# A decoder layer on eight cores: maxima of the inner attention from 32-row bands of the queries, in four banks, and written orders for three engines

### Which function is being tuned?

```python
def _msa(x, w_qkv, w_proj):
    b, n, d = x.shape
    qkv = (x @ w_qkv).reshape(b, n, 3, H, DK)
    q = qkv[:, :, 0].transpose(0, 2, 1, 3)
    k = qkv[:, :, 1].transpose(0, 2, 1, 3)
    v = qkv[:, :, 2].transpose(0, 2, 1, 3)
    attn = jnp.einsum('bhnd,bhmd->bhnm', q, k) * (1.0 / np.sqrt(DK))
    attn = jax.nn.softmax(attn, axis=-1)
    y = jnp.einsum('bhnm,bhmd->bhnd', attn, v)
    y = y.transpose(0, 2, 1, 3).reshape(b, n, d)
    return y @ w_proj
...
    x = x + _msa(_layernorm(x, ln1_w, ln1_b), w_qkv, w_proj)
    x = x + _moe_mlp(_layernorm(x, ln2_w, ln2_b), gate_w, gate_b, w1, w2)
    return x
x = x + _L0_attn_ref(_layernorm(x, axis=-1), L0_attn_Wq, L0_attn_Wk, L0_attn_Wv, L0_attn_Wo)
x = x + _L0_xattn_ref(_layernorm(x, axis=-1), ctx_768, mask_BxS2_bk0, L0_xattn_W_q, L0_xattn_W_k, L0_xattn_W_v, L0_xattn_W_o, L0_xattn_b_o)
x = x + _L0_ffn_ref(_layernorm(x, axis=-1), L0_ffn_ln1_w, L0_ffn_ln1_b, L0_ffn_w_qkv, L0_ffn_w_proj, L0_ffn_ln2_w, L0_ffn_ln2_b, L0_ffn_gate_w, L0_ffn_gate_b, L0_ffn_w1, L0_ffn_w2)
```

### Which lines change?

The maxima's products no longer read the padded 128-row blocks: each head's product takes the 32 rows of its band from the packed queries (`qparts`) and from the keys, and two heads are made in one step. They go to four banks (`MAXB` and `MISC`) instead of two. The keys' four projections go to `MISC` and the two score banks, so that two of them no longer wait for a bank; the first two scores wait for the key parts that read those banks. `qparts` moves from `onorm` to `xlo`. The shared list of steps is replaced by three written lists, one for each engine: the values' product stands behind the first pair of maxima, the maxima of the first two groups stand ahead of the first score, and score, output and maxima steps alternate one by one.

```diff
--- before.py
+++ after.py
@@ -193,23 +193,19 @@
 
 
 
-def inner_plan():
-    plan = [("keys", 0), ("keys", 1), ("round", 0), ("block", 0), ("parts", 0), ("block", 1), ("block", 2), ("block", 3), ("values", 0)]
-    plan += [("max", 0), ("max", 1), ("keys", 2), ("round", 1), ("max", 2), ("max", 3), ("round", 2), ("parts", 1), ("rows", 0),
-             ("max", 4), ("max", 5)]
-    ahead = {0: [("parts", 2)], 2: [("keys", 3), ("round", 3)], 4: [("parts", 3)]}
-    for i in range(0, MH, 2):
-        plan += ahead.get(i, [])
-        plan += [("max", n) for n in (i + 6, i + 7) if n < MH]
-        if i % QT == 2 and i + 2 < MH:
-            plan.append(("rows", i // QT + 1))
-        plan += [("score", i), ("score", i + 1)]
-        if i >= 2:
-            plan += [("out", i - 2), ("out", i - 1)]
-    return plan + [("out", MH - 2), ("out", MH - 1)]
-
-
-INNER = inner_plan()
+INNER_PE = """keys0 keys1 keys2 pair00 values0 keys3 pair01 pair10 pair11 rows0 score0 score1 pair20 score2 out0 score3 rows1
+    pair21 out1 out2 score4 pair30 score5 out3 rows2 pair31 score6 out4 score7 out5 score8 out6 score9 rows3 out7 score10 out8
+    score11 out9 score12 out10 score13 out11 score14 out12 score15 out13 out14 out15"""
+INNER_DVE = """parts0 block1 max0 max1 parts1 max2 max3 parts2 parts3 max4 max5 max6 max7 max8 max9 max10 max11 max12 max13 max14 max15"""
+INNER_ACT = """round0 round1 block0 round2 block2 round3 block3 values0 rows0 score0 score1 score2 score3 rows1 score4 score5 rows2 score6
+    score7 score8 score9 rows3 score10 score11 score12 score13 score14 score15"""
+
+
+def inner_steps(text):
+    for word in text.split():
+        kind = word.rstrip("0123456789")
+        yield kind, word[len(kind):]
+
 
 
 def decoder_kernel(nc, x, mask, first_w, rest_w, cos_sin, w_v, wo_att, aux_q, aux_k, prep_w, prep_ctx, bo_x, ln_cols, w_msa, w_mv, w_proj, split_cols, gate_w, gate_b, expert_id, w1, w2, out):
@@ -295,7 +291,7 @@
         gateb, eid = sb("gateb", [P, E]), sb("eid", [P, E])
         lg = sb("lg", [P, 4, E])
         lgm = sb("lgm", [P, 2])
-        qparts = onorm[:, 0].bitcast(F32R)
+        qparts = xlo[:]
         diag = rden[:].bitcast(BF16).rearrange("p (e q) -> p e q", e=E)
         idnb, onesb = sb("idnb", [P, P], BF16), sb("onesb", [P, P], BF16)
         xm = rope_s[:, 0:2].rearrange("p a l -> p (a l)").rearrange("p (e q) -> p e q", e=E)
@@ -363,6 +359,12 @@
         def early_bank(i, turned):
 
             return STB[turned] if i == 1 else OUTB
+
+        def key_bank(g):
+            return (MISC + STB)[g]
+
+        def max_bank(j):
+            return (MAXB + MISC)[j]
 
         def score_bank(g, t):
             return MAXB[t - 2] if g == MG - 1 and t >= 2 else STB[t % 2]
@@ -724,19 +726,18 @@
 
 
             def keys_of(g):
-                if g >= 2:
-                    pe.wait_ge(m_kd, g - 1)
-                nc.tensor.matmul(MISC[g % 2][:], wm[:, g, 1], xnT[:], start=True, stop=True).then_inc(m_k, 1)
-
-            def max_scores(n):
-                g, j = n // 4, n % 4
-                if g == 0:
-                    pe.wait_ge(m_qd[j], 1)
-                if j == 0:
-                    pe.wait_ge(m_kd, g + 1)
-                if n >= 2:
-                    pe.wait_ge(m_mx, n - 1)
-                nc.tensor.matmul(MAXB[n % 2][:], qblk[:, g, j], mk[:, g], start=True, stop=True).then_inc(m_sq, 1)
+                nc.tensor.matmul(key_bank(g)[:], wm[:, g, 1], xnT[:], start=True, stop=True).then_inc(m_k, 1)
+
+            def max_pair(g, half):
+                if (g, half) == (0, 0):
+                    pe.wait_ge(m_qs, 1)
+                pe.wait_ge(m_kd, max(g + 1, 2 * half))
+                if g >= 1:
+                    pe.wait_ge(m_mx, 4 * (g - 1) + 2 * half + 2)
+                for j in (2 * half, 2 * half + 1):
+                    rows = slice(32 * j, 32 * j + 32)
+                    ins = nc.tensor.matmul(max_bank(j)[:], qparts[rows, g * P:(g + 1) * P], mk[rows, g], start=True, stop=True)
+                    ins.then_inc(m_sq, 1)
 
             def max_rows(g):
                 pe.wait_ge(m_mx, 4 * g + 4)
@@ -749,6 +750,11 @@
             def scores(g, t):
                 if t == 0:
                     pe.wait_ge(m_mrow, g + 1)
+                if g == 0 and t == 0:
+                    for j in range(4):
+                        pe.wait_ge(m_qd[j], 1)
+                if g == 0 and t < 2:
+                    pe.wait_ge(m_kd, 3 + t)
                 if g == MG - 1 and t >= 2:
                     pe.wait_ge(m_mx, MH)
                 elif QT * g + t >= 2:
@@ -774,22 +780,25 @@
             ins.then_inc(m_q, 1)
             pe.wait_ge(f_xT1, 1)
             pe.wait_ge(x_res, 2)
-            keys_of(0)
-            keys_of(1)
-            for t in range(QT):
-                ins = nc.tensor.matmul(OUTB[:, t * P:(t + 1) * P], xnT[:, t * P:(t + 1) * P], wmv[:], start=True, stop=True)
-            ins.then_inc(m_v, 1)
-            for kind, i in INNER:
-                if kind == "keys" and i >= 2:
-                    keys_of(i)
-                elif kind == "max":
-                    max_scores(i)
+
+            def values():
+                for t in range(QT):
+                    ins = nc.tensor.matmul(OUTB[:, t * P:(t + 1) * P], xnT[:, t * P:(t + 1) * P], wmv[:], start=True, stop=True)
+                ins.then_inc(m_v, 1)
+
+            for kind, i in inner_steps(INNER_PE):
+                if kind == "keys":
+                    keys_of(int(i))
+                elif kind == "values":
+                    values()
+                elif kind == "pair":
+                    max_pair(int(i[0]), int(i[1]))
                 elif kind == "rows":
-                    max_rows(i)
+                    max_rows(int(i))
                 elif kind == "score":
-                    scores(i // QT, i % QT)
+                    scores(int(i) // QT, int(i) % QT)
                 elif kind == "out":
-                    outputs(i // QT, i % QT)
+                    outputs(int(i) // QT, int(i) % QT)
 
 
             pe.wait_ge(y_act, 1)
@@ -1060,25 +1069,25 @@
 
             def key_parts(g):
                 dve.wait_ge(m_kr, g + 1)
-                nc.vector.scalar_tensor_tensor(out=mk[:, g], in0=mround[:, g % 2], scalar=splitc[:, 1:2], in1=MISC[g % 2][:],
+                nc.vector.scalar_tensor_tensor(out=mk[:, g], in0=mround[:, g % 2], scalar=splitc[:, 1:2], in1=key_bank(g)[:],
                                                op0=ALU.mult, op1=ALU.add).then_inc(m_kd, 1)
 
             def maximum(n):
-                dve.wait_ge(m_sq, n + 1)
-                nc.vector.tensor_reduce(mmax[:, n:n + 1], MAXB[n % 2][:], AX.X, ALU.max, negate=True).then_inc(m_mx, 1)
+                dve.wait_ge(m_sq, n // 2 * 2 + 2)
+                nc.vector.tensor_reduce(mmax[:, n:n + 1], max_bank(n % 4)[:], AX.X, ALU.max, negate=True).then_inc(m_mx, 1)
 
             dve.wait_ge(m_qr, 1)
             nc.vector.scalar_tensor_tensor(out=qparts, in0=otsb[:, 1], scalar=splitc[:, 0:1], in1=ROWB[:],
                                            op0=ALU.mult, op1=ALU.add).then_inc(m_qs, 1)
             dve.wait_ge(m_zero, 1)
             dve.wait_ge(m_qs, 1)
-            for kind, i in INNER:
+            for kind, i in inner_steps(INNER_DVE):
                 if kind == "parts":
-                    key_parts(i)
-                elif kind == "block" and i == 1:
-                    query_block(nc.vector.tensor_copy, i)
+                    key_parts(int(i))
+                elif kind == "block":
+                    query_block(nc.vector.tensor_copy, int(i))
                 elif kind == "max":
-                    maximum(i)
+                    maximum(int(i))
 
             dve.wait_ge(y_pe, 1)
             turned = MISC[0][:].rearrange("p (h c) -> p h c", h=MH)
@@ -1310,14 +1319,15 @@
                 act.wait_ge(m_k, g + 1)
                 if g >= 2:
                     act.wait_ge(m_kd, g - 1)
-                nc.scalar.activation(mround[:, g % 2].bitcast(F32R), MISC[g % 2][:], ACT.Identity, bias=splitc[:, 2:3]).then_inc(m_kr, 1)
+                nc.scalar.activation(mround[:, g % 2].bitcast(F32R), key_bank(g)[:], ACT.Identity, bias=splitc[:, 2:3]).then_inc(m_kr, 1)
 
             act.wait_ge(m_q, 1)
             nc.scalar.copy(otsb[:, 1].bitcast(F32R), ROWB[:]).then_inc(m_qr, 1)
-            for kind, i in INNER:
+            for kind, i in inner_steps(INNER_ACT):
+                i = int(i)
                 if kind == "round":
                     rounded_keys(i)
-                elif kind == "block" and i != 1:
+                elif kind == "block":
                     if i == 0:
                         act.wait_ge(m_zero, 1)
                         act.wait_ge(m_qs, 1)
@@ -1329,6 +1339,7 @@
                                    OUTB[:].rearrange("p (n c) -> p n c", c=DK)).then_inc(m_vd, 1)
                 elif kind == "rows":
                     act.wait_ge(m_m, i + 1)
```

(1 more changed line is left out.)

### Where does the old version spend its time?

How to read it: one execution, slowest core, us unless ns; L and a number is a source line. 1 busy time by engine, 2 the same in 40 slices (tenths; PEclk the granted TensorE clock), 3 DMA queues, 4 the chain that set the end, 5 groups by cost and what they waited for, 6 DMA issues and landing times. The chain is left out here.

```text
span 200.0 us, 3283 instructions; the slowest of 8 cores (196.7 to 200.0 us)
## 1 busy us (share of the span) xinstructions
PE 183.6 (92%) x1184; PEld 122.2 (61%) x1184; DVE 130.5 (65%) x237; ACT 114.3 (57%) x208; POOL 105.9 (53%) x90
## 2 busy tenths in 40 slices
PE   7988689999999899999999999988999699988994
PEld 7856467745554655657466455375986256567974
DVE  1698859786988876949747431275866867216744
ACT  2399496796988566685546455292316547760030
POOL 7314757759675797676977574837021980003000
PEclk9999999999999999999999999999999969999999
DMA  4995063734233865673773000000000000000000
GB/s 75 269 249 132 2 157 70 192 68 98 54 117 108 193 155 141 176 185 100 186 123 105 1 3 3 0 2 0 3 0 3 0 0 0 3 0 3 0 0 13
DMA packets 10955, 14.95 MB, mean 75 GB/s; under 512 B 4187, under 2 KB 5467, under 8 KB 10908
## 3 DMA queue, kind: packets, MB, share of 16 engines
q1 hardware_dynamic: 10940, 14.75, 30.5%
HBM read 8.36 MB, written 0.07 MB: 42 GB/s over the span
## 5 line engine op out<-in xcount | busy, mean ns | idle before, releaser
L964 DVE TENSOR_REDUCE mneg<-bank 128x1 fp32r<-128x512 f32 x64 | 43.2, 686 | 20.3 <-PE bank L565 19.4
L1253 ACT ACTIVATE probs<-bank 128x512 f32<-128x512 f32 x64 | 37.9, 599 | 23.8 <-PE bank L598 23.1
L1395 POOL TENSOR_TENSOR psums<-psums,probs 128x512 f32<-128x512 f32 x32 | 45.2, 1413 | 8.7 <-ACT probs L1253 7.0
L565 PE MATMUL bank<-khaux,qaux 96*128 96x512 f32 x64 | 28.2, 448 | 5.0 <-DVE mneg L964 2.2
L605 PE MATMUL bank<-probs,vst 128*64 128x512 f32 x128 | 30.8, 604 | 0.0
L597 PE MATMUL bank<-qaux,khaux 97*128 97x512 f32 x64 | 28.6, 446 | 0.6 <-ACT probs L1253 0.5
L1395 POOL TENSOR_TENSOR psums<-probs 128x512 f32<-128x512 f32 x16 | 20.4, 1277 | 11.4 <-ACT probs L1253 11.4
L565 PEld LDWEIGHTS bank<-khaux,qaux 96*128 96x128 f32 x64 | 19.6, 309 | 11.2 <-DVE mneg L964 5.0
L598 PE MATMUL bank<-qfull,klohi 128*128 128x512 f32 x64 | 25.6, 399 | 0.0
L648 PE MATMUL bank<-onesb 128*128 128x128 bf16 x329 | 24.1, 235 | 1.4 <-DVE onesb L873 1.1
L648 PEld LDWEIGHTS bank<-onesb 128*128 128x128 bf16 x329 | 22.1, 107 | 2.9 <-DVE onesb L873 1.1
(11 more groups left out here) (201 smaller groups left out, 297.1 us busy)
## 6 DMA issues: line engine op xcount, KB each, us to landing
qfull<-qhi SPq DMA_DIRECT2D x16, 128.0 KB, 2.4
qfull<-qlo SPq DMA_DIRECT2D x16, 128.0 KB, 2.4
warena<-in_w SPq DMA_DIRECT2D x4, 512.0 KB, 3.9
w2s<-in_w SPq DMA_DIRECT2D x4, 512.0 KB, 4.6
qaux<-qhi SPq DMA_DIRECT2D x15, 128.0 KB, 2.3
cossin<-in_cos_sin SPq DMA_DIRECT2D x1, 512.0 KB, 7.0
warena<-in_rest_w SPq DMA_DIRECT2D x1, 512.0 KB, 8.1
prepw<-in_prep_w SPq DMA_DIRECT2D x1, 512.0 KB, 10.0
```

What stands on the lines that cost most here:

```text
L565: nc.tensor.matmul(MAXB[t % 2][:], qaux[0:MROW, u].rearrange("k (q t) -> k t q", t=QT)[:, t], khaux[0:MROW, g], start=True, stop=True).the ...
L964: nc.vector.tensor_reduce(mneg[:, n % 2, t:t + 1], MAXB[t % 2][:], AX.X, ALU.max, negate=True).then_inc(a_mx, 1)
L1253: nc.scalar.activation(probs[:, n % 4, t], STB[t % 2][:], ACT.Exp, scale=HD ** -0.5).then_inc(a_exp, 1)
L1395: ins = nc.gpsimd.tensor_tensor(sums, probs[:, n % 4, 0] if t == 1 else sums, probs[:, n % 4, t], ALU.add)
```

### How fast was the old version?

| | us |
|---|---|
| time before, median of 3 runs | 201.97 |
| lowest and highest | 201.94, 202.22 |
| the profiled execution's own time | 201.83 |
| its span, slowest core (core 0) | 200.0 |
| span of the fastest core (core 2) | 196.7 |
| busy on core 0: TensorE, VectorE, ScalarE, GpSimd | 183.6, 130.5, 114.3, 105.9 |

### What was expected?

The prediction took TensorE to bound the kernel where the change acts. Savings of 0.58 + 0.5 + 0.8, about 1.9 us, with the clock kept as it was, gave 200.1 us, range 198.4 to 201.8.

### What happened to the run time?

New time over old: 1.0502, so slower.

The changed kernel takes 212.38 us (median of 7 runs, 211.53 to 213.20) against 202.22 us for the kernel before (7 runs beside it, 201.94 to 203.21): a ratio of 1.0502, 95% interval 1.0471 to 1.0534. It is 10.2 us slower, where 1.9 us less was forecast. The slowest core's span is 210.2 us, before 200.0.

The account below looks back on a forecast made before the run.

Parts of the forecast that it names:

- open term: TensorE's granted clock around the first inner score: half speed at 161 us, full again from 165 us, kept as it is.
- strongest case against itself: Inner attention: TensorE less busy, half speed twice as long, up to 2 us more, bands not overlapping: 202.9 us; slower 0.14.
- The scores and outputs were taken as unchanged: Inner attention: the change leaves scores, outputs and exponentials as they are.
- The gain of 1.9 us: Inner attention on TensorE: sum of 0.58, 0.5 and 0.8 us, about 1.9 us less; faster by over 0.2% 0.76.
- The first, 0.58 us: Behind the first score: four pairs of maxima instead of five, taking 0.58 us off TensorE.
- The second, 0.5 us: Ahead of the first score: fourth key projection moved to where TensorE idles on VectorE, counted as 0.5 us.
- The third, 0.8 us: Four remaining pairs: overlapping 32-row bands cut each from 0.58 to about 0.3 us; 1.1 us possible, about 0.8 taken.
- The first score hardly moved: First inner score, at 161.17 us, hardly moves: second pair waits for key parts; first row product stands behind more maxima.
- escaping the old dip: Half-speed stretch from 161 us: were it up to 4 us long, escaping it would give up to 2 us more.

### Why was the prediction wrong?

The main cause is TensorE's clock. In the changed kernel every core is granted 0.50 of full speed (1.2 GHz) from about 161 us on, for 17 to 31 us, through most or all of the part behind the first inner score; before, one core of eight was at half speed there, for 3.4 us. With 42 fillers (small products whose results nobody reads) in TensorE's waits ahead of the first score, and the change otherwise whole, the clock stayed at 1.00 there on all cores and the kernel took 1.0012 times the kernel before (interval 0.9978 to 1.0045), where the changed kernel takes 1.0502 times. From the first score to the turn of the outputs (the first product behind the last output) it takes 25.0 to 25.2 us on five cores of the changed kernel and 22.0 to 24.8 on three, 15.9 us with the fillers, and 14.7 us before on the cores at full clock: about 9.2 us for the clock and 1.2 us for the order of steps. The slowest core of the kernel before was the one that dipped, with 15.9 us there. So between the slowest cores the stretch grew by 9.3 us; the way to the first score got 0.4 us shorter, and 1.1 us came behind the turn, over which half speed lasted. With 0.2 us at the start these are the measured 10.2.

*The failed step: the clock was kept as it was.* The prediction saw that TensorE idled from 157 us, was granted half speed at 161 us and recovered by 165 us; it put that aside as an open term and carried the same stretch over. The change made both sides of it worse. The clock falls on more cores: between the first key projection and the first score TensorE was idle 1.9 us on each of the eight cores before, and one fell; in the changed kernel it was idle 2.3 us, and all eight fell. The other runs have the same order: 2.3 to 2.6 us idle with narrow maxima alone in the old order, and 3.5 with the new orders and padded maxima, all eight cores fell; 0.3 us and less with fillers, none. Why just this one core fell before, with the same idle time as the seven others, stays open. And the clock comes back later. Narrow maxima alone in the old order cost a ratio of 1.0121, with half speed for 6.8 us; new orders with padded maxima cost 1.0209, with half speed for 3.4 to 6.8 us and a first score 2.2 us or more later. Both together make it last: 17 to 31 us, and 10 to 17 us once the scores and outputs go in twos (1.0268). The Trainium skill says, in "TensorE: Matmul & The Clock Gate", Part 1, that "the default state is throttled, and activity releases the throttle"; the trace agrees, as fillers whose results nobody reads held 1.00 where the same kernel without them fell to 0.50.

*The other side was named, and sized at 2 us.* The forecast's strongest case against itself was just this mechanism, thinner products and half speed for twice as long, at 202.9 us. The time is 212.4 us. It took the stretch at half speed to be 8 us at most, and the runs show that its length is not carried over from the old kernel. At half speed one score and one output take 1.31 us against 0.78 at full, and in that rhythm the clock did not return on the slowest core in the 14 us between its last maximum and its last output; on the two cores that fared best it returned after 17 us. Why just this mix keeps it down, by its gaps, its 32-column outputs or its narrow maxima, was not separated beyond these combinations of narrow or padded maxima with the old order, the new one and twos.

*The scores and outputs were taken as unchanged.* The forecast said that the change leaves them as they are. It regroups them from two and two to one and one, and at full clock that costs 1.2 us: 15.9 us behind the first score against 14.7. Put back in twos, with the clock held, it took 14.6 us. A single score holds TensorE for 0.43 us until the output behind it starts, two scores together for 0.61 to 0.66 us. The Trainium skill, "TensorEngine Tiling (Array Packing)", Key Properties, says that changing the tiling mode drains the engine; the runs agree in so far as a whole-array score and a 32-column output in turn cost 0.78 us a step, 1.56 for two, and in twos the kernel took about 1.4 for two of each where no maxima stood between them.

*The gain of 1.9 us was not there at equal clock either.* It was the sum of three terms. The first, 0.58 us for one pair of maxima less behind the first score, was a misreading: the kernel before already made eight of the sixteen maxima ahead of that score, so four pairs stood behind it before and after, and the term is nothing. The second, 0.5 us for a key projection moved ahead, was not measured by itself. The third, 0.8 us for maxima that overlap in their 32-row bands, was too high. The bands do overlap: four maxima in 0.55 us, two in 0.50. But a pair then holds TensorE for 0.43 us up to the next product, where 0.3 was hoped for and 0.58 stood before, and two scores behind it take 0.66 us instead of 0.56. So a pair saves 0.05 us where scores follow it and 0.15 where row products follow, and the four give 0.2 to 0.6 us. In all, with the clock held and the order in twos, TensorE had 0.7 us less work in that stretch and not 1.9. And TensorE was not as much the bound as the forecast took from its busy share: the stretch became only 0.1 us shorter. TensorE now waited 0.29 and 0.17 us for VectorE's maxima and 0.23 us for ScalarE's copy of a maxima's row, together 0.7 us; no row of the kernel before shows such a wait there. Ahead of the first score 9.1 us became 9.0. With the clock held on both sides the change in twos and the kernel before it are the same (0.9929 and 0.9920 of the kernel before without fillers). Whether a faster way to the row maxima would shorten the 14.6 us was not tried.

*What held.* The first score hardly moved: 8.9 us behind the first key projection against 9.1. It held for a reason that the forecast did not name. With padded maxima the new order needs 11.1 us or more there, because the second pair waits for the query blocks; reading the unpadded queries buys those 2.2 us back. The estimate that escaping the old dip would give up to 2 us held as well: fillers in the kernel before, which kept all eight cores at full speed there, gave 0.8% or 1.6 us.

### What carries over to other kernels?

Before work on TensorE is made smaller or moved, look at the granted clock of the stretch ahead of it. Here one core of eight dipped for 3.4 us, and a change that left TensorE 0.4 us idler in the 9 us ahead put all eight at half speed. A stretch at half speed can't be taken over from the old kernel's profile: here its length went from 3.4 to 31 us with the kind and order of the products. Price the change once with fillers in the idle places, which here separated 9 us of clock from 1 us of order. In this kernel products of unlike array shape went faster in groups than one by one. And count in the kernel's own list of steps what a change really moves: a term of 0.58 us was for a move that had been made already.

### What did the runs show of the hardware?

- The dip of 3.4 us on one core became 17 to 31 us on all of them, with TensorE shown as busy 4.00 us in each window of 4 us shown between the first score and 185 us. The count of products beside the busy time (26 against 53 in 4 us) and the granted clock showed it; the busy share did not.
- 42 small bf16 products, some 2.3 us of TensorE's time in places where it waited, saved 5% of the kernel; 28 in the kernel before gave 0.8%.
- Two fp32 products of 32 rows by 512 columns in different bands took 0.50 us and four took 0.55 us, but a pair left a step of 0.43 us to the whole-array product behind it, and the two of those took 0.66 us instead of 0.56. So a pair gained 0.05 us over whole-array products where two whole-array scores followed.
